# Raw weights in pairs, factors split once and spread through memory, adapter low parts first

**Profiler page.** One profiled execution on the slowest core, in us unless ns is written; L12 is line 12 of the kernel. 1 busy time (PEld: TensorE's weight loads), 2 busy tenths in 40 slices (PEclk: granted clock), 3 DMA queues, 4 the chain that ended last, 5 costly groups with the idle time before them and its releaser, 6 DMA issues.

```text
span 628.5 us, 8117 instructions
## 1 busy us (share of the span) xinstructions
PE 606.4 (96%) x2904; PEld 494.0 (79%) x2904; DVE 481.1 (77%) x597; ACT 297.0 (47%) x418; POOL 298.8 (48%) x226
## 2 busy tenths in 40 slices
PE   8999859999997989999999999999999999999997
PEld 7777648788775868888888888888788888888886
DVE  6797747676865899977436878746689998999988
ACT  4755114334332354453112545425548887478860
POOL 6565035124514104683022658360003788958897
PEclk9999969999998999999999999999999999999999
DMA  7873690254034202411213111151233212321203
GB/s 245 213 204 60 173 246 14 76 134 118 13 84 128 70 27 67 168 30 59 64 33 100 34 34 30 59 116 34 80 101 100 64 58 64 101 67 64 62 27 134
DMA packets 29580, 55.88 MB, mean 89 GB/s; under 512 B 10149, under 2 KB 13605, under 8 KB 29221
## 3 DMA queue, kind: packets, MB, share of 16 engines
q1 hardware_dynamic: 27716, 52.51, 28.9%
q0 software_dynamic: 1536, 2.33, 1.7%
q10 hardware_dynamic: 288, 0.52, 0.2%
HBM read 48.47 MB, written 5.84 MB: 86 GB/s over the span
## 4 chain that ended last, share of the span: by engine, by line
PE 82%; DVE 7%; DMA 6%; issue 1%; ACT 1%; SPq 1%; POOL 1%; POOLq 0%; DVEq 0%
PE ps_down L2381 5%; PE ps_down L2382 5%; PE ps_down L2383 5%; PE ps_gate L2650 3%; PE ps_gate L2649 3%; PE ps_up L2649 3%; PE ps_up L2650 3%; PE ps_m L2649 3%; PE ps_m L2650 3%; PE ps_down L2649 3%; PE ps_down L2650 3%; PE ps_gate L2489 3%; PE ps_gate L2491 3%; PE ps_gate L2490 3%; PE ps_up L2489 2%; PE ps_up L2490 2%
## 5 line engine op out<-in xcount | busy, mean ns | idle before, releaser
L1132 POOL TENSOR_TENSOR up_sum<-up_sum,up_more 128x1024 f32<-128x1024 f32 x14 | 33.7, 2407 | 62.0 <-DVE up_more L1945 62.0
L1091 POOL TENSOR_TENSOR act_lo<-up,act_hi 128x512 fp32r<-128x512 f32 x14 | 18.2, 1298 | 68.0 <-ACT act_hi L1456 68.0
L2381 PE MATMUL ps_down<-act_hi,w_hi 128*128 128x512 f32 x112 | 43.9, 392 | 0.0
L1011 POOL TENSOR_TENSOR cond_total<-w_raw 128x512 f32<-128x512 f32 x8 | 11.2, 1396 | 68.6 <-DMA w_raw<-in_cond_gu 38.2
L2382 PE MATMUL ps_down<-act_lo,w_hi 128*128 128x512 f32 x112 | 43.6, 390 | 0.0
L2383 PE MATMUL ps_down<-act_hi,w_lo 128*128 128x512 f32 x112 | 43.6, 389 | 0.0
L1945 DVE SCALAR_TENSOR_TENSOR gate_sum<-ps_up,s_group,gate_sum 128x1024 f32<-128x1024 f32 x28 | 35.8, 1280 | 3.6 <-PE ps_up L2650 3.6
L1688 DVE TENSOR_TENSOR w_lo<-w_total,w_hi 128x512 fp32r<-128x512 f32 (+1 forms) x28 | 28.0, 1000 | 13.3 <-ACT w_hi L1450 12.9
L1144 POOL TENSOR_TENSOR act_lo<-gate_sum,act_hi 128x1024 fp32r<-128x1024 f32 x14 | 33.7, 2417 | 6.3 <-DVE gate_sum L1953 6.3
L1450 ACT ACTIVATE w_hi<-w_total 128x512 fp32r<-128x512 f32 (+1 forms) x28 | 20.7, 738 | 30.1 <-POOL w_total L1085 19.3
L2204 DVE TENSOR_TENSOR xp<-xp,ps_down 128x512 f32<-128x512 f32 x20 | 13.6, 684 | 27.4 <-PE ps_down L2383 27.4
(11 more groups left out here) (424 smaller groups left out, 2057.0 us busy)
## 6 DMA issues: line engine op xcount, KB each, us to landing
w_int<-in_ffn_gu SPq DMA_DIRECT2D x14, 512.0 KB, 3.6
w_raw<-in_cond_gu SPq DMA_DIRECT2D x9, 512.0 KB, 6.0
w_raw<-in_ffn_gu SPq DMA_DIRECT2D x9, 512.0 KB, 3.5
w_raw<-in_ffn_dn SPq DMA_DIRECT2D x8, 448.0 KB, 3.2
w_int<-in_ffn_dn SPq DMA_DIRECT2D x8, 448.0 KB, 3.3
b_rows<-b_split SPq DMA_DIRECT2D x12, 256.0 KB, 4.8
xp<-in_x SPq DMA_DIRECT2D x8, 256.0 KB, 5.0
w_raw_third<-in_ffn_gu SPq DMA_DIRECT2D x4, 512.0 KB, 3.6
```

Of the source, the lines that this page charges most:

```text
L1132: nc.gpsimd.tensor_tensor(up_sum[:, u % 3, :], up_sum[:, u % 3, :], up_more[:, u % 2, :], ALU.add).then_inc(up_done, 1)
L2381: nc.tensor.matmul(ps[:, :], weights_hi[:, cols], rhs_hi(k), start=start and n == 0, stop=False)
```

**Starting point.**

- time, median of 3 runs: 631.68 us (631.31 to 633.65)
- time of the profiled execution: 630.1 us
- its span: 628.5 us
- PE busy: 606.4 us (96%)
- DVE busy: 481.1 us (77%)
- ACT / POOL busy: 297.0 us (47%) / 298.8 us (48%)
- granted clock, mean: 0.986
- chain that ended last: PE 82%, DVE 7%, DMA 6%

**Task.**

```python
# layer 0, "cond": per batch entry an adapter of rank 16 is picked by an index
gate = x @ W_gate.T + 0.5 * (x @ A_gate[i].T) @ B_gate[i].T     # 512 -> 1376
up   = x @ W_up.T   + 0.5 * (x @ A_up[i].T)   @ B_up[i].T
act  = silu(gate) * up
down = act @ W_down.T + 0.5 * (act @ A_down[i].T) @ B_down[i].T # 1376 -> 512
# layer 0, "ffn0": each weight is scaled by a rank-4 product
def linear(x, w, su, sv): return x @ (w * (su @ sv)).T
x = x + linear(silu(linear(down, gate)) * linear(down, up), down_w)   # 512 -> 1792 -> 512
# layer 1, "cond1" (512 -> 512 with bias and adapters) and "ffn1" (int4 weights) follow
```

**Patch.**

1. Two output tiles of a cond down share one raw slot and come with one load (two where the columns lie in two tensors): the tiles of a down phase take two slots' worth of turns, not four. `w_raw_first` is gone, and the first ffn0 tile uses a slot in its turn.
2. The factors are loaded once as 96x288 values, split once into high and low parts, stored to memory and spread from there to the rows that use them (18 copies); the selection by row on VectorE is gone.
3. The rest of the adapter rows (`b_rest`) is loaded ahead of cond tile 3's end, placed where the factors' rows lie later, and its high part made in tile 3. Its high part and the factors' parts lie in `xp` until they are stored, and VectorE waits for these stores.
4. In cond down a and b the weight pieces of the next tile come before the evictions; the SyncE order of loads changes accordingly.
5. In cond down c `lo_of_t_down` comes ahead of `first_product`, the pieces of the first ffn0 tile after the first eviction, the product of the second behind `x_low(2)`. The sum for product 6 stays on GpSimd; its low part stands right behind the first eviction of tile 2.

```diff
+def halves_raw(layer, kind):
+
+    return (layer, kind) == ("cond", "down")
...
-        s0 += name == "ffn0 gate/up a"
         phases.append(Phase(name, kind, layer, part, tiles, first, t0, s0, g0, d0, loads, prep))
         t0 += tiles
-        s0 += tiles
+        s0 += tiles // 2 if halves_raw(layer, kind) else tiles
...
+            if halves_raw(ph.layer, ph.kind):
+                slot = (ph.s0 + j // 2) % 2
+                if j % 2:
+                    raw[ph.name, j] = raw[ph.name, j - 1]
+                    holder[slot] = ph.t0 + j
                     continue
+            if ph.layer == "ffn0" and ph.kind == "gate_up" and (ph.part or j):
...
-        ring = at["lora0"] + 6 * KB
-        b_raw = [place("b_raw0", [P, B_FIRST], F32, at["lora_b1"]), place("b_raw1", [P, B_REST], F32, ring)]
-        b_lo = [place("b_lo0", [P, B_FIRST], F32R, at["lora_b1"]), place("b_lo1", [P, B_REST], F32R, ring)]
+        b_raw = [place("b_raw0", [P, B_FIRST], F32, at["lora_b1"]), place("b_raw1", [P, B_REST], F32, at["pack"])]
+        b_lo = [place("b_lo0", [P, B_FIRST], F32R, at["lora_b1"]), place("b_lo1", [P, B_REST], F32R, at["pack"])]
         b_hi_first = place("b_hi0", [P, B_FIRST], F32R, at["lora_b1"] + 4 * KB)
-        b_hi_rest = [place("b_hi1", [P, B_CUT], F32R, ring + 4 * B_REST), place("b_hi2", [P, B_REST - B_CUT], F32R, at["w"] + 12 * KB)]
+        b_hi_rest = place("b_hi1", [P, B_REST], F32R, at["xp"] + 7 * KB)
+        factor_raw = place("factor_raw", [FACTOR_ROWS, FACTOR_COLS], F32, at["xp"] + 4 * KB)
+        factor_lo = place("factor_lo", [FACTOR_ROWS, FACTOR_COLS], F32R, at["xp"] + 4 * KB)
+        factor_hi = place("factor_hi", [FACTOR_ROWS, FACTOR_COLS], F32R, at["xp"] + 5 * KB + 512)
+        factor_split = nc.dram_tensor("factor_split", (3, 2 * SR, PACK), F32, kind="Internal").ap()
...
-        w_raw_first = place("w_raw_first", [P, WT], F32, x_at[7])
...
-        pack_raw = place("pack_raw", [P, PACK], F32, at["xp"] + 16 * KB - 4 * PACK)
...
-            return (ph.s0 + jj) % 2
+            return jj % 2 if halves_raw(ph.layer, ph.kind) else (ph.s0 + jj) % 2
+
+        def tile_raw(ph, o, n):
+
+            s, start = raw_of[ph.name, o].slot, o % 2 * WT // 2 if halves_raw(ph.layer, ph.kind) else 0
+            return w_raw[:, s, start:start + n]
...
+            def load_down(ph, pair):
+
+                here, n = raw_of[ph.name, 2 * pair], full_columns(ph)
+                sp.wait_ge(w_ready, here.before)
+                both = w_raw[:, here.slot, :].rearrange("p (o n) -> p o n", o=2)
+                first, second = (d[name][2 * pair:2 * pair + 2].rearrange("o p n -> p o n") for name in ("cond_dn_a", "cond_dn_b"))
+                early = max(0, min(n, (CUT - ph.first) * P))
+                late = max(0, ph.first - CUT) * P
+                if early:
+                    sp.dma_start(both[:, :, 0:early], first[:, :, ph.first * P:ph.first * P + early]).then_inc(raw_in[here.slot], 16)
+                if early < n:
+                    sp.dma_start(both[:, :, early:n], second[:, :, late:late + n - early]).then_inc(raw_in[here.slot], 16)
...
                 if here.slot == 2:
-                    sp.wait_ge(pack_ready, 2)
...
             spread_b(1)
-            sp.wait_ge(pack_zero, 2)
-            for q in range(4):
-                for v in range(4):
-                    row = 32 * q + SR * v
-                    sp.dma_start(pack_raw[row:row + SR, :], d["factors"][min(q, 2)]).then_inc(pack_in, 16)
-            load(down_a, 0)
-            load(down_a, 1)
-            sp.wait_ge(cond_seven, cond_step(3, "u1"))
             for b in range(BC, NB):
                 load_b(sp, b, indices[b], 1, b_rest_in[b // BC])
-            load(down_a, 2)
+            sp.wait_ge(t_sums, CH)
+            sp.wait_ge(cond_x_summed, 5)
+            sp.dma_start(factor_raw[:, :], d["factors"].rearrange("n r (q c) -> (n r q) c", c=FACTOR_COLS)).then_inc(factor_in, 16)
+
+            def store_factors(value, half):
+
+                for n in range(3):
+                    sp.dma_start(factor_split[n, half * SR:(half + 1) * SR, :].rearrange("r (q c) -> (r q) c", c=FACTOR_COLS),
+                                 value[quarter(n), :].bitcast(F32)).then_inc(factor_stored, 16)
+
+            def spread_factors(n):
+
+                long, short = factor_split[n, :, 0:F1], factor_split[n, :, F1:PACK]
+                for part in range(2):
+                    row = PR * n + 2 * SR * part
+                    sp.dma_start(pack_long[row:row + 2 * SR, :].bitcast(F32), long).then_inc(pack_in, 16)
+                for row in range(0, 4 * SR, SR):
+                    to, half = PR * n + row, row // (2 * SR)
+                    sp.dma_start(pack_short[to:to + SR, n, :].bitcast(F32), short[half * SR:(half + 1) * SR, :]).then_inc(pack_in, 16)
+
+            load_down(down_a, 0)
+            load_down(down_a, 1)
             sp.wait_ge(b_hi_done, 3)
-            store_b(b_hi_rest[0][:, :].bitcast(F32), 0, B_FIRST, b_stored[2])
-            store_b(b_hi_rest[1][:, :].bitcast(F32), 0, B_FIRST + B_CUT, b_stored[2])
-            load(down_a, 3)
+            store_b(b_hi_rest[:, :].bitcast(F32), 0, B_FIRST, b_stored[2])
+            sp.wait_ge(factor_hi_done, 1)
+            store_factors(factor_hi, 0)
+            sp.wait_ge(factor_lo_done, 1)
+            store_factors(factor_lo, 1)
+            load(gu_b, 0)
             sp.wait_ge(b_ready, 3)
-            store_b(b_lo[1][:, :].bitcast(F32), 1, B_FIRST, b_stored[2])
-            load(gu_b, 0)
-            sp.wait_ge(b_stored[2], 16 * 3)
+            store_b(b_lo[1][:, :].bitcast(F32), 1, B_FIRST, b_stored[3])
+            load(gu_b, 1)
+            sp.wait_ge(b_stored[2], 16)
+            sp.wait_ge(b_stored[3], 16)
+            sp.wait_ge(cond_seven, cond_step(3, "u1"))
             spread_b(2)
-            load(gu_b, 1)
             load(gu_b, 2)
-            load(down_b, 0)
-            load(down_b, 1)
+            sp.wait_ge(pack_zero, 2)
+            sp.wait_ge(factor_stored, 16 * 6)
+            for n in range(3):
+                spread_factors(n)
+            load_down(down_b, 0)
             sp.wait_ge(cond_seven, cond_step(5, "u1"))
             sp.dma_start(tail_raw[:, :, :], d["cond_dn_tail"].rearrange("o p n -> p o n")).then_inc(tail_in, 16)
+            load_down(down_b, 1)
             sp.wait_ge(tail_hi_done, 1)
             sp.dma_start(tail_split[0].rearrange("p (o n) -> p o n", n=P), tail_hi[:, :, :].bitcast(F32)).then_inc(tail_stored, 16)
             sp.wait_ge(tail_lo_done, 1)
             sp.dma_start(tail_split[1].rearrange("p (o n) -> p o n", n=P), tail_lo[:, :, :].bitcast(F32)).then_inc(tail_stored, 16)
-            load(down_b, 2)
-            load(down_b, 3)
+            load(gu_c, 0)
             sp.wait_ge(cond_seven, cond_step(6, "u1"))
             spread_b(3)
-            load(gu_c, 0)
             load(gu_c, 1)
             sp.wait_ge(down_ready, down_b.d0 + CH * HK)
             spread_b(4)
             load(gu_c, 2)
             load(gu_c, 3)
-            load(down_c, 0)
-            load(down_c, 1)
+            load_down(down_c, 0)
+            load_down(down_c, 1)
             sp.wait_ge(tail_stored, 16 * 2)
             sp.wait_ge(cond_seven, cond_step(9, "7"))
             fill(filled_hi, 0)
+            load_seven(phases[6], 0)
             sp.wait_ge(cond_seven, cond_step(NKD - 1, "u1"))
             fill(filled_lo, 1)
...
-            sp.dma_start(w_raw_first[:, :], d["ffn0_gu"][0]).then_inc(first_raw_in, 16)
-            for o in range(2, HK):
-                load(down_c, o)
...
-            pool.wait_ge(t_sums, CH)
-            pool.wait_ge(cond_x_summed, 5)
-            nc.gpsimd.memset(pack_raw[:, :], 0.0).then_inc(pack_zero, 1)
             pool.wait_ge(a_dn_in, 16 * 2 * NB)
             for rows, k0, k1 in ((P, 0, NKD - 1), (F0_TAIL, NKD - 1, NKD)):
                 nc.gpsimd.tensor_copy(a_dn[0:rows, k0:k1, :, :],
                                       a_dn_raw[0:rows, :, k0 * R:k1 * R].rearrange("p b (k r) -> p k b r", r=R)).then_inc(a_dn_ready, 1)
+            for b in range(BC):
+                load_b(pool, b, indices[b], 1, b_rest_in[b // BC])
             pool.wait_ge(a_dn_ready, 2)
             pool.wait_ge(cond_diff, 1)
             cond_sums(3)
             for t in range(3):
                 cond_act_lo(t)
-            pool.wait_ge(cond_seven, cond_step(3, "u1"))
-            for b in range(BC):
-                load_b(pool, b, indices[b], 1, b_rest_in[b // BC])
             cond_sums(4)
+            pool.wait_ge(b_stored[3], 16)
+            nc.gpsimd.memset(pack_long[:, :].bitcast(F32), 0.0).then_inc(pack_zero, 1)
+            nc.gpsimd.memset(pack_short[:, :, :].bitcast(F32), 0.0).then_inc(pack_zero, 1)
             cond_sums(5)
...
-                nc.scalar.activation(b_hi_rest[0][:, :], b_raw[1][:, 0:B_CUT], ACT.Copy)
```

(167 more changed lines are left out.)

**Effect.** Faster: a run takes 2.9% less time than it did.

The new kernel takes 613.54 us (median of 4 runs, 610.34 to 616.47) against 631.49 us (4 runs, 629.65 to 633.65): ratio 0.9713, 95% interval 0.9654 to 0.9773. The gain is 17.9 us by the medians, and 14.3 to 21.9 us by the interval. The profiled executions took 630.1 and 614.47 us, with spans of 628.5 and 612.9 us; these two traces differ by 15.6 us, which is what can be laid out by stage.

What follows compares the result with a forecast made beforehand. TensorE, 96% busy, was taken to set the time, so only its idle stretches and the low clock behind them could be won: 9.7 + 5 = 14.7 us, 631.7 - 14.7 = 617.0 us, 8 times in 10 between 612 and 625.

Steps and rivals of the forecast that it cites:

- TensorE waits 9.5 us for the third output tile's low part: Cond down a: TensorE idles 9.5 us, behind a late raw load, factor and adapter work, and a gate/up piece standing ahead.
- Pairs bring all four tiles before the phase, and the selection by row is gone: Cond down a: paired loads bring all four down tiles before the phase and row selection goes, removing the 9.5 us wait.
- Up to 10.9 us, of which 9.5 to 10: Cond down a: up to 10.9 us can return; 9.5 to 10 counted, as new stores, waits and early pieces may leave waiting.
- The 1.4 us of lower clock: Cond down a: when TensorE resumes, six products stand 0.43 us apart instead of 0.23, costing some 1.4 us more.
- VectorE is nearly full, so TensorE's 7 us can't all be kept: 4 to 6 us: Cond down c: VectorE is nearly full from 195.47 to 227.49 us and ffn0 waits for x parts; gain 4 to 6 us.
- With the low parts first this wait goes: Cond down c: low parts first removes the adapters' 4.3 us wait and about 2.8 us of half clock.
- The other phases only shift: All phases besides cond down a and c: they show no idle TensorE and only shift in time.
- VectorE waits for the stores, and the time stays at 632 us: Cond down a: store waits and late adapter rows could make an equally long chain; with the second gain swallowed, 632 us.

**Why the prediction was right, and where its steps missed.**

The forecast was 617 us, between 612 and 625, as a sum of 9.7 us in cond down a and 5 us in cond down c, 14.7 us in all. Measured were 613.54 us, 17.9 us less than before (14.3 to 21.9), inside that range.

In the two traces, whose spans differ by 15.6 us, both terms were too small: the two phases gave back 11.14 and 7.18 us. The sum came near by luck in part, since the stages that it put at nothing took 1.72 and 0.96 us more.

**The main cause.** TensorE was 96% busy, and the change ends the two long idle stretches it had, with the lower clock behind each. In cond down a, 9.5 us of idle came from one chain. The rest of the adapter rows was loaded late, from 59 us on. VectorE made their low part only at 74.1 us, after its work on the factors and two evictions. The queue issued the load of the next gate/up tile only behind the store of that low part, at 77.1 us. And that tile's first piece stood ahead of the last down tile's high and low part on ScalarE and VectorE. The phase took 34.19 us and takes 23.05. With these three put back into the new kernel (rows loaded late, the gate/up tile's load behind their store, the old order on ScalarE and VectorE) it took 32.53 us, so they make 9.5 of the 11.1 us in this phase; the late tile and the old order alone, with early rows, made 1.4. Over the whole span the three cost 7.1 us, because with late rows TensorE came to the phase 2.2 us earlier. In cond down c the chain began with the load of the first ffn0 tile, on which VectorE's first product waited while the adapters' low parts waited behind that product. The load was issued 1.1 us after the phase began and landed 7.5 us later; now it is issued 5.6 us before the phase. The stretch from the start of cond down c to VectorE's first ffn0 `diff` took 40.55 us and takes 33.37; with the load put back to its old place and the product first it took 40.80.

**"TensorE waits 9.5 us for the third output tile's low part": the wait was there, the tile was wrong.** It is the fourth and last: TensorE had three tiles' matmuls done, and 24 matmuls, one tile, were left when it resumed at 86.1 us. The load issued at 61.1 us and put at the head of the chain was the third's, used in time. What bound first was the order of ScalarE and VectorE: in the old kernel, the fourth tile put ahead of the next tile's piece took the phase to 28.46 us, without pairs and without any other load order. Then the fourth tile's own load bound, for 2.6 us: the queue issued it at 73.4 us, behind the store of the adapter rows' high part.

**"Pairs bring all four tiles before the phase, and the selection by row is gone": at most part of the reason.** Both were still so when the late rows, the late tile and the old order, put back into the new kernel, made TensorE wait 6.9 us, and the phase was then only 1.7 us shorter than in the old kernel. No run had the pairs or the factor split taken out alone, so what each is worth beside early rows stays open.

**"Up to 10.9 us, of which 9.5 to 10": the ceiling was the right number.** The 1.4 us of lower clock had been added rightly: after the wait seven matmuls took 3.03 us from the start of the first to that of the eighth, and 0.23 us each is 1.6 us. The phase gave back 11.14 us, and no wait was left in it of the early pieces and stores. The discount for them, about 1.4 us, wasn't needed in this phase; a cost of early rows shows in the stage ahead of it instead.

**"VectorE is nearly full, so TensorE's 7 us can't all be kept: 4 to 6 us": the term that failed in size.** The stage gave back 7.18 us. (The 7 us were a wait of 4.3 us and an estimate of 2.8 us at the lower clock; by the spacing in the old trace the second is nearer 2.3 us, twelve matmuls 0.21 us apart instead of 0.12 and six 0.43 instead of 0.23.) Two things were read as fixed that weren't. VectorE's 32 us from its first product or low part to the first `diff` held 2.40 us of waiting for the second raw tile and 1.8 us by which the low parts were stretched because GpSimd's sums ran beside them (4.11 us; 2.29 us in the new kernel, where GpSimd's work overlaps only the first of the four). Both went: the second product now has work ahead of it while its tile lands, and the sums start after the low parts. VectorE's chain is 29.5 us long instead of 32.0, and begins 3.8 us after the start of the phase instead of 8.5: 4.7 and 2.5 make the 7.2. (Of the 4.2 us that went, some came back as short waits, the longest 1.03 us for the adapters' products.) The new place of the second product needs the early load: with the load late and that place kept, VectorE waited 2.5 us for a high part of ScalarE's instead, and its chain took 32.8 us. The caution itself was sound where the loads stay late. With only the low parts put first in the old kernel, TensorE's 4.3 us at the adapters became 1.8 us of waiting for an eviction and 2.9 us at a first ffn0 product (1.0 us there before), and the kernel gained 0.24% (629.18 us against 630.74).

The stretch of 1.8 us is a conflict of ports. The Trainium skill, "SBUF — State Buffer", section "Who interferes with whom", says that a VectorE instruction with two SBUF inputs contends with a GpSimd instruction that reads SBUF, the later one waiting until the other is finished. The traces agree. In the old kernel the second, third and fourth of the low parts each ended 0.28 us after the GpSimd sum that they had met. And a low part 128x1024 that begins 0.45 us into a GpSimd sum of 2.40 us takes 3.03 us, and 1.22 us when GpSimd does nothing beside it (timelines of GpSimd and VectorE, old kernel):

```profile
209.19 2.40 POOL L1066 TENSOR_TENSOR x_total<-xp 128x1024 f32<-128x1024 f32 x1 [8.64 <-DVE xp L2204]
209.64 3.03 DVE L1688 TENSOR_TENSOR x_lo<-xp,x_hi 128x1024 fp32r<-128x1024 f32 x1 [0.53 <-ACT x_hi L1431]
...
214.78 1.22 DVE L1688 TENSOR_TENSOR x_lo<-x_total,x_hi 128x1024 fp32r<-128x1024 f32 x1
```

**"With the low parts first this wait goes": right, but small by itself.** In the new kernel the product put first again lengthened the stage by 0.44 us in the trace (the median of four runs rose by 2.7 us, to 616.20 us, and the intervals of the two kernels' ratios overlap). The load put late as well lengthened it by 7.0 us more. The late load with the low parts first was not run in the new kernel, so how load and order share the 7 us isn't split further.

**"The other phases only shift": a term put at nothing that cost 2.7 us in the traces.** From the start of gate/up b to that of cond down c the time rose from 93.93 to 94.89 us; 0.6 us of it are two short waits for `act_lo` ahead of down products. All kernels with a changed cond down a show such a rise (94.66 to 95.92 us); its cause was not searched for. The stage ahead of cond down a rose from 58.82 to 60.54 us. With early adapter rows it took 59.44 to 60.54 us in four traces, with late rows 58.34 us in the new kernel and 58.68 to 58.82 us in the old one, so about 1 us seems to be the price of the early rows; no run tested it alone.

**"VectorE waits for the stores, and the time stays at 632 us": didn't come.** In cond down a VectorE made its pieces, evictions and low parts without a pause between 65.2 and 74.6 us. When the adapter rows came late, it did wait 1.7 us for the store of their high part, while the late tile kept TensorE waiting anyway.

**The two levels of the clock.** The matmuls with 512 columns stand 0.43 us apart behind both long waits, at the lower level, and 0.23 us elsewhere. The Trainium skill, "TensorE: Matmul & The Clock Gate", section "Wait — 56ns, not 53.3ns?", gives 426.7 ns for them at 1.2 GHz and 215.7 ns at 2.4 GHz; the first agrees, the second is below the 0.23 us of these traces, where the measured number counts. The new kernel's granted clock was 1.00 from 183 to 191 us; before the change it was 0.64 from 196 to 204 us, in the same work.

**What to carry to other kernels.**

When one queue issues loads in program order behind waits, and an in-order engine makes operands of several tiles, follow the wait back through both orders: the operand that TensorE lacks may have been loaded long before and stand behind a piece whose load was issued late. Break the chain at its head, where the last load waits for work that could be done earlier; a change of order further down gives only a part (5.7 of 11.1 us here, 1.8 of 7.2). Then look at the stages ahead too, where the work that was moved up may cost something (about 1 us here). And before a busy engine is taken as the next bound, subtract from its busy time what waits and port conflicts put there, since the same change may move those too.

**What was not expected of the hardware.**

Four low parts of 32x256 on VectorE took 2.29 us where GpSimd's work overlapped only the first of them, and 4.10 to 4.16 us beside GpSimd's sums, in both the old and the new kernel. One of them took 0.42 us alone and up to 1.42 us beside a sum: a small instruction of a critical chain can lose more than twice its own length to an engine that isn't on it.
